# Head attention: VectorE's group work behind the masked outputs, TensorE's first product of the maxima ahead of the product back to rows

## The edit

On VectorE, the once-in-a-group work other than `values` moves up: it now stands straight behind the masked outputs, ahead of the first reduction of the maxima and of `scale`. `values` stays behind `scale`. On TensorE, the first product of the maxima and `natural` change places. The instructions themselves are the same.

```diff
@@ -840,16 +840,8 @@
                             outputs(g, q, b - 1)
                         elif not first:
                             outputs(g - 1, (q - 1) % 4, 3)
-                        if front:
-                            maxima(g + 1, v, b, 0)
-                        if b > 0:
-                            scale(g, u, b - 1)
-                        elif not first:
-                            scale(g - 1, v, 3)
                         if b == 0 and front == 2 and g + 3 < NG:
                             norm(g + 3, v)
-                        if b == 1 and front == 2:
-                            values(g + 2, (q + 2) % 4)
                         if b == 1 and not first:
                             gate_logits(g - 1, v)
                         if b == 2 and not first:
@@ -860,6 +852,14 @@
                             alive(g + 1, (q + 1) % 4)
                         if b == 3 and g >= 2:
                             normed(g - 2, u)
+                        if front:
+                            maxima(g + 1, v, b, 0)
+                        if b > 0:
+                            scale(g, u, b - 1)
+                        elif not first:
+                            scale(g - 1, v, 3)
+                        if b == 1 and front == 2:
+                            values(g + 2, (q + 2) % 4)
                         if front:
                             maxima(g + 1, v, b, 1)
 
@@ -1068,10 +1068,10 @@
                             if front:
                                 pe.wait_ge(S["ct"], 2 * (g + 1) + 1)
                         scores(g, q, b)
+                        if front:
+                            maxima(g + 1, (q + 1) % 4, b, 0)
                         if before:
                             natural(*((g, b - 1) if b else (g - 1, 3)))
-                        if front:
-                            maxima(g + 1, (q + 1) % 4, b, 0)
                         pe.wait_ge(S["ex"], 2 * s + 1)
                         if b == 0:
                             if front == 2:
```

## What the kernel has to compute

```python
sx = jnp.einsum('bsh,ndh->bnsd', x, hl_w) + hl_b[None, :, None, :]
pad = sx == 0
q = jnp.einsum('bnsd,neod->bneso', sx, wq)
k = jnp.einsum('bnsd,nod->bnso', sx, wk)
v = jnp.einsum('bnsd,nod->bnso', sx, wv)
causal = jnp.where(jnp.tril(jnp.ones((s, s), bool)), 0.0, -jnp.inf).astype(x.dtype)
scores = jnp.einsum('bnesd,bntd->bnest', q, k) * d ** 0.5 + causal
att = jax.nn.softmax(scores, axis=-1)
qkv = jnp.einsum('bnest,bntd->bnesd', att, v)
qkv = jnp.where(pad[:, :, None], 0.0, qkv)
out = jnp.transpose(qkv, (0, 1, 3, 2, 4)).reshape(b, nh, s, ne * d)
gs = jax.nn.softmax(jnp.einsum('bnsf,nef->bnse', out, gate_w) + gate_b[None, :, None, :], axis=-1)
mixed = jnp.einsum('bnsed,bnse->bnsd', out.reshape(b, nh, s, ne, d), gs)
resid = sx[jnp.arange(nh), jnp.arange(nh)]
hn = layernorm(mixed + resid, ln_g, ln_b)
```

## The kernel as it stood

| | before |
|---|---|
| time, median of 3 runs | 1132.93 us (1129.7 to 1133.19) |
| profiled execution, time / span | 1132.29 / 1130.4 us |
| TensorE busy | 996.2 us (88%) |
| VectorE busy | 820.6 us (73%) |
| ScalarE busy | 528.9 us (47%) |
| GpSimd busy | 266.0 us (24%) |
| mean granted clock of TensorE | 0.937 of full speed |

### One profiled run, no edit

The page is one execution under the profiler, slowest core; times in us unless marked ns, Lnnn a source line. Parts: engine busy times, 40 slices in busy tenths (PEclk is TensorE's granted clock), DMA queues, the critical chain, the costliest instruction groups (busy, mean ns, idle before and its releaser), DMA issues.

```text
span 1130.4 us, 25338 instructions
## 1 busy us (share of the span) xinstructions
PE 996.2 (88%) x8958; PEld 638.8 (57%) x8958; DVE 820.6 (73%) x2654; ACT 528.9 (47%) x946; POOL 266.0 (24%) x340
## 2 busy tenths in 40 slices
PE   5998879986999999999999999999999999867885
PEld 4988869973455555555555555555555555434554
DVE  3899979993667777777777777777777776745775
ACT  0111134442455555555555555555555555435663
POOL 0111110001022232223222322232223322342443
PEclk9966689995899999999999999999999999989997
DMA  4433200000000000000000000000000000000112
GB/s 108 102 106 98 79 2 2 1 1 19 12 12 19 15 13 12 17 17 13 12 13 21 12 12 12 22 12 12 12 22 12 12 12 22 3 1 10 47 42 53
DMA packets 52583, 29.02 MB, mean 26 GB/s; under 512 B 41682, under 2 KB 44130, under 8 KB 52466
## 3 DMA queue, kind: packets, MB, share of 16 engines
q1 hardware_dynamic: 39922, 20.76, 7.3%
q10 hardware_dynamic: 12544, 6.71, 2.2%
HBM read 13.80 MB, written 4.19 MB: 16 GB/s over the span
## 4 chain that ended last, share of the span: by engine, by line
PE 40%; DVE 29%; issue 5%; POOL 2%; ACT 1%; SPq 0%; DMA 0%; POOLq 0%; DVEq 0%; ACTq 0%
PE bank L1041 12%; DVE c_nmax L774 12%; PE bank L1010 5%; DVE c_om L783 5%; PE bank L1022 4%; PE bank L996 4%; PE bank L1034 4%; DVE c_xn L485 3%; PE bank L978 2%; PE bank L986 2%; POOL c_qk L1206 2%; PE bank L1340 2%; PE bank L1011 2%; DVE c_oz L795 1%; DVE c_lg L800 1%
## 5 line engine op out<-in xcount | busy, mean ns | idle before, releaser
L774 DVE TENSOR_REDUCE c_nmax<-bank 128x4 f32<-128x512 f32 (+3 forms) x512 | 226.8, 485 | 197.6 <-PE bank L1011 197.4
L920 ACT ACTIVATE c_p<-bank 128x1024 f32<-128x1024 f32 x256 | 248.1, 1021 | 204.6 <-PE bank L1026 204.6
L714 POOL TENSOR_TENSOR c_oz<-c_oz,c_gs 128x256 f32<-128x256 f32 x128 | 78.3, 644 | 556.1 <-DVE c_gs L816 556.1
L1041 PE MATMUL bank<-w_sel,c_om 128*128 128x84 f32 x1024 | 143.9, 284 | 44.8 <-DVE c_om L783 44.8
L1041 PEld LDWEIGHTS bank<-w_sel,c_om 128*128 128x128 f32 x1024 | 124.2, 191 | 66.6 <-DVE c_om L783 65.5
L1010 PE MATMUL bank<-c_kbd,c_qk 128*128 128x512 bf16 (+3 forms) x512 | 142.6, 313 | 5.9 <-DVE c_nmax L774 2.0
L1022 PE MATMUL bank<-c_qk 32*128 32x512 f32 x1024 | 146.9, 643 | 0.4 <-DMA c_qk<-c_nmax_t 0.4
L1034 PE MATMUL bank<-c_p,c_v 128*32 128x512 f32 x1024 | 136.4, 604 | 3.0 <-ACT c_p L920 3.0
L906 ACT ACTIVATE c_qk<-bank,w_b_q 128x512 f32<-128x512 f32 x128 | 81.0, 684 | 60.1 <-PE bank L996 60.1
L1022 PEld LDWEIGHTS bank<-c_qk 32*128 32x128 f32 x1024 | 40.2, 183 | 107.2 <-issue 56.0
L1011 PE MATMUL bank<-w_tri,w_onehot 128*128 128x128 bf16 x512 | 97.9, 220 | 0.0
(11 more groups left out here) (176 smaller groups left out, 1555.4 us busy)
## 6 DMA issues: line engine op xcount, KB each, us to landing
c_kbd<-c_qk SPq DMA_DIRECT2D x128, 64.0 KB, 2.0
a_id_rows<-in_x SPq DMA_DIRECT2D x16, 256.0 KB, 3.3
a_id_rows<-in_x ACTq DMA_DIRECT2D x16, 256.0 KB, 3.4
c_qk<-c_nmax_t SPq DMA_DIRECT2D x256, 4.0 KB
out_h<-c_qk SPq DMA_DIRECT2D x16, 256.0 KB, 2.6
a_pe_rows<-in_table SPq DMA_DIRECT2D x64, 32.0 KB, 2.2
a_pe_rows<-in_table ACTq DMA_DIRECT2D x64, 32.0 KB, 2.1
cst<-in_consts SPq DMA_DIRECT2D x1, 642.0 KB, 4.6
```

Of the source, the lines that this page charges most:

```text
L774: i = dve.tensor_reduce(nmax[:, u, b // 2, :, b % 2, a], MB[(3 * b + j) % 2][:, at:at + NH * w] .rearrange("p (n w) -> p n w", n=NH), X, A ...
L920: act.activation(P[:, b % 2, 2 * h:2 * h + 2, :].rearrange("p n c -> p (n c)"), banks[:, 2 * h * 512:(2 * h + 2) * 512], ACT.Exp).then_inc ...
L1041: m = pe.matmul(ZB[:, e * Z_COLS:(e + 1) * Z_COLS], om[:, b % 2, e, :], sel[:, e, :], start=True, stop=True)
```

## On the chip

Faster: a run takes 5.6% less time than it did.

| | before | after |
|---|---|---|
| time, median | 1132.65 us (1129.7 to 1133.19) | 1068.34 us (1066.59 to 1069.24) |
| ratio to before | | 0.9435 (95% interval 0.9414 to 0.9456) |
| profiled execution, time / span | 1132.29 / 1130.4 us | 1067.72 / 1065.8 us |
| TensorE busy / not busy | 996.2 / 134.2 us | 980.7 / 85.1 us |
| VectorE busy | 820.6 us (73%) | 840.3 us (79%) |

The medians are of four runs each. The kernel became 64.3 us faster. "Not busy" is span less busy time: it fell by 49.1 us, and the busy time itself fell by 15.5 us, though TensorE ran the same 8958 products. In the steady stretch (330 to 900 us) the granted clock is 1.00 in both, the upper of its two levels (2.4 GHz), so it has no part in what changes there.

What follows compares the result with a forecast made beforehand. TensorE was taken to bound the head attention, waiting for VectorE's masked outputs: 1132.9 less 44.8 us idle is 1088, with about 2 us taken back, so 1090 us, between 1083 and 1108.

Steps and rivals of the forecast that it cites:

- what bounds the stage: Head attention: TensorE sets the time; almost all its idle time is the product back waiting for VectorE's masked outputs, 44.8 us.
- about a microsecond: VectorE in the head attention: late reductions and masked outputs come about a microsecond earlier with the group's work behind the masked outputs.
- either part alone closes most of the gap: Ahead of the product back: TensorE's or VectorE's reordering alone should close most of the gap, 0.63 us in the round shown.
- TensorE's part: TensorE puts the first product of the maxima, 0.39 us, with its mask product behind, into the gap ahead of the product back.
- The sum: Whole kernel: 1132.9 less 44.8 is 1088 us; about 2 us taken back for waits that stay or move, giving 1090 us.
- The term of 44.8 us: TensorE's idle time ahead of the product back (line 1041) over the whole kernel, subtracted from 1132.9 us.
- the wait for the bank: Third product of the maxima: TensorE needs the first reduction's bank only there, after the queries or keys; no wait seen.
- The strongest counter-case of the prediction: Group's work delays the first reduction; TensorE waits at every third product, about 0.4 us in 128 rounds: near 1138 us; slower 0.03.

## Afterwards

### Why the direction was right and the size too small

**The main cause.** The kernel became 64.3 us faster because TensorE, which bounds the head attention, no longer waits for VectorE's masked outputs ahead of the product that turns them back to rows (line 1041, below "the product back"). A group of four rounds took 22.77 us before (scores of the same round at 559.58 and 582.35 us) and takes 20.62 us after (560.66 and 581.28): 2.15 us less, in about 30 groups 64.5 us. From the first scores to the last the head attention takes 651.3 us where it took 715.2: 63.9 us of the change lie in it. VectorE's half of the change alone (the group's work behind the masked outputs, TensorE's order as before) takes the wait away, with the idle time ahead of the product back going from 44.8 to 0.8 us, and gives 1085.1 us. TensorE's half alone (the first product of the maxima ahead of the product back, VectorE's order as before) leaves 8.4 us of that idle time and gives 1083.7 us. The scores (line 1022) and the product back of a group, before:

```profile
559.58 1.14 PE L1022 MATMUL bank<-c_qk 32*128 32x512 f32 x8
...
561.25 1.12 PE L1041 MATMUL bank<-w_sel,c_om 128*128 128x84 f32 x8 [0.30 <-DVE c_om L783]
...
564.71 1.14 PE L1022 MATMUL bank<-c_qk 32*128 32x512 f32 x8
...
566.61 1.12 PE L1041 MATMUL bank<-w_sel,c_om 128*128 128x84 f32 x8 [0.54 <-DVE c_om L783]
...
570.88 1.14 PE L1022 MATMUL bank<-c_qk 32*128 32x512 f32 x8
...
572.87 1.12 PE L1041 MATMUL bank<-w_sel,c_om 128*128 128x84 f32 x8 [0.63 <-DVE c_om L783]
...
576.99 1.14 PE L1022 MATMUL bank<-c_qk 32*128 32x512 f32 x8
...
578.34 1.12 PE L1041 MATMUL bank<-w_sel,c_om 128*128 128x84 f32 x8
...
582.35 1.14 PE L1022 MATMUL bank<-c_qk 32*128 32x512 f32 x8
```

And the scores of one round in two groups, after:

```profile
560.66 1.14 PE L1022 MATMUL bank<-c_qk 32*128 32x512 f32 x8
...
581.28 1.14 PE L1022 MATMUL bank<-c_qk 32*128 32x512 f32 x8
```

**Right: what bounds the stage, and what the change does to it.** The prediction said that TensorE sets the time, that nearly all of its idle time has one releaser, and that VectorE's late reductions of the round before delay the masked outputs. After the change the masked outputs come 1.0 us earlier in the round, as forecast ("about a microsecond"), and TensorE's products follow each other without a gap in the steady stretch.

**Right: either part alone closes most of the gap; the reason given for TensorE's part was not the whole.** TensorE's half alone takes 49.0 us off and VectorE's 47.6, together they take 64.3. They overlap because they are two ways to close the same gap. VectorE's half brings the masked outputs forward. TensorE's half, the prediction said, puts the first product of the maxima into the gap (0.39 us, and its mask product behind); by starts that product with its mask takes 0.30 us, less than the 0.38 to 0.70 us that the waits of three rounds cost. What it did not name is that this half brings the masked outputs forward too: VectorE's first reduction gets its product sooner, and all behind it on VectorE moves up (in the round b = 1 the masked outputs start 0.83 us after the scores and not 1.16). VectorE's half gains nothing more where TensorE no longer waits; what it adds to the other half is the one round behind the gate logits and values, where the masked outputs were still as late as before (1.26 us after the scores; 0.40 us lost there).

**Wrong: the idle time was taken as the most that could be gained.** The sum was 1132.9 less the 44.8 us shown idle, and 2 us were given back, which made 1090 us; the whole range (1083 to 1108) lay above the measured 1068.3. The term of 44.8 us was too small, since the idle time shown ahead of a product is less than what the wait costs. In the kernel before, the product back started 1.67, 1.90, 1.99 and 1.35 us after the scores in the four rounds of a group. With VectorE's half alone, in the same order of products and without the wait, it starts 1.29 us after them. So the wait cost 0.38 + 0.61 + 0.70 + 0.06 = 1.75 us a group, and 0.30 + 0.54 + 0.63 + 0 = 1.47 were shown; in about 30 groups that is 52 us in place of 44. The rest lay under the record of the product ahead, which reaches past the start that the next one would have had. The changed kernel with the product back made to wait for the first reduction as well showed the same in the large: one run lost 128.6 us, 99.2 us of them shown as idle time ahead of the held product, and TensorE's busy time rose by 30.6 us with the same products.

The Trainium skill (page "Perfetto Trace Analysis", section "Tensor Engine Instruction (MATMUL, LD_WEIGHTS)") says that TensorE's end times are estimated from the size of the instruction and a delay of SBUF, not observed. The trace agrees: the record of a product of line 1011 is 0.22 us long whether the next product starts 0.05 us after it or, held by a wait, 1.00 us after it.

**Wrong: no wait was seen at the third product of the maxima.** The prediction put the wait for the bank at nothing. There was one already, in the first round of each group (b = 0), where only short products stand between the first and the third. Before, the third product started 0.62 us after the second (608.35 to 608.97):

```profile
608.35 0.33 PE L1010 MATMUL bank<-c_kbd,c_qk 128*128 128x384 bf16 x1
...
608.97 0.10 PEld L1010 LDWEIGHTS bank<-c_kbd,c_qk 128*128 128x128 bf16 x1 [0.29 <-DVE c_nmax L774]
608.97 0.29 PE L1010 MATMUL bank<-c_kbd,c_qk 128*128 128x256 bf16 x1
```

After, it starts 0.34 us behind it:

```profile
600.30 0.33 PE L1010 MATMUL bank<-c_kbd,c_qk 128*128 128x384 bf16 x1
...
600.64 0.28 PE L1010 MATMUL bank<-c_kbd,c_qk 128*128 128x256 bf16 x1
```

In the next group it is 0.34 us again (620.92 to 621.26). So 0.26 to 0.28 us a group were lost there, of which the products' rows showed 0.11. TensorE's half removes it, because the first product, and with it the first reduction, now comes ahead of the product back. The row of these products with 5.9 us of idle time on the page of before pointed at it. The strongest counter-case of the prediction, that the group's work would delay this reduction enough to make TensorE wait in every round, did not come: the page after lists 0.6 us for it in the whole kernel.

**Not counted: the order itself.** With no wait in either order, putting the first product of the maxima back behind the product back in three rounds of four cost 5.5 us in the medians (1073.8 against 1068.3, with runs of 1070.8 to 1078.6) and 0.10 us a group in the traces. So the order is worth 0.03 to 0.06 us a round, some 4 to 7 us in all: the smaller part of the 20 us by which the gain passed the idle time shown ahead of the product back. Why this order is the cheaper one is not shown.

**The sum that would have held,** for a group: 1.75 us for the wait for the masked outputs, 0.26 for the wait at the third product, 0.13 for the order (0.10 in three rounds): 2.14 us, of the 2.15 between 22.77 and 20.62. In about 30 groups that is 52, 8 and 4 us. The rows of before give the second. The first took a trace without the wait: before, every round of a group had some of it, so none shows the 1.29 us from the scores to the product back. The third took an experiment.

### What to carry to other kernels

Where TensorE is the bound and waits, price the wait by starts: the time from the start of one product to the start of the next, against the same pair where nothing waits, not by the idle time shown between them. Where an engine waits in every round for a result of the bounding engine, work that comes once in a while belongs into that idle time, and not ahead of the result that the bounding engine waits for. Two changes that close the same gap do not add: here each alone gave three quarters of what both gave.

### What the runs showed of the hardware

A wait of TensorE hid 0.07 to 0.08 us when it followed the short mask products (line 1026), where a wait of 0.06 us was not shown at all, and 0.16 to 0.17 us when it followed a product of 128x128 bf16 (line 1011), under records that show it as busy. So busy time can fall with the same products: 996.2 to 980.7 us, while in the steady stretch the granted clock was 1.00 in both.

The weight load's row, which said 0.28 us where the products showed 0.11, gave the wait at the third product in full. It is no measure everywhere: ahead of the product back it showed 0.48 us in a round of the kernel before whose wait cost 0.38 (606.78 us), and 0.84 us ahead of the scores (line 1022) in the changed kernel, whose products show no gap there (601.90 us).

The Trainium skill (page "TensorE: Matmul & The Clock Gate", section "Step-by-step: what each phase is for") says that the drain of one product overlaps the fill of the next. The trace agrees: the 0.22 us of line 1011 cost 0.05 us in a stream without waits.
